# Attention values multiplied in four blocks per unit, with five buffers of probabilities

**Profiler page.** One profiled execution on the slowest core, in us unless ns is written; L12 is line 12 of the kernel. 1 busy time (PEld: TensorE's weight loads), 2 busy tenths in 40 slices (PEclk: granted clock), 3 DMA queues, 4 the chain that ended last, 5 costly groups with the idle time before them and its releaser, 6 DMA issues. The chain is left out here.

```text
span 3003.4 us, 50279 instructions
## 1 busy us (share of the span) xinstructions
PE 2638.1 (88%) x17882; PEld 1378.3 (46%) x17882; DVE 2194.2 (73%) x3458; ACT 1674.5 (56%) x3171; POOL 737.0 (25%) x912
## 2 busy tenths in 40 slices
PE   6999994899999999999999999999998892247867
PEld 3666661344444444444444444444443781135656
DVE  6989874677777777777777777777773676694156
ACT  3555550577777777777777777777777220000222
POOL 4555542122112112112112211211211110002523
PEclk9999995899999999999999999999999895556989
DMA  5888889465665565566566566566550881002587
GB/s 167 231 234 236 240 219 154 67 97 92 97 106 86 93 107 88 92 105 91 94 101 94 93 98 104 87 95 107 87 92 30 274 274 29 0 0 65 119 300 265
DMA packets 372129, 376.32 MB, mean 125 GB/s; under 512 B 44672, under 2 KB 292736, under 8 KB 371936
## 3 DMA queue, kind: packets, MB, share of 16 engines
q1 hardware_dynamic: 365552, 359.62, 58.4%
q0 software_dynamic: 6384, 14.11, 2.1%
HBM read 217.77 MB, written 154.27 MB: 124 GB/s over the span
## 5 line engine op out<-in xcount | busy, mean ns | idle before, releaser
L762 DVE TENSOR_REDUCE b_block_max<-b_sm 128x8 f32<-128x1024 f32 x1152 | 1356.8, 1219 | 394.2 <-PE b_sm L644 393.5
L735 ACT ACTIVATE b_probs<-b_st 128x512 f32<-128x512 f32 x2304 | 1262.3, 600 | 479.9 <-PE b_st L667 466.3
L667 PE MATMUL b_st<-b_qs,b_ks 99*128 99x512 bf16 (+3 forms) x3072 | 786.0, 327 | 15.6 <-DMA b_qs<-b_mrows 12.4
L626 PE MATMUL b_sm<-b_ks,b_qs 96*128 96x512 bf16 (+3 forms) x3072 | 710.6, 331 | 46.0 <-DMA b_ks<-qk_scratch 26.4
L684 PE MATMUL b_acc<-b_probs,b_vv 128*32 128x512 f32 (+3 forms) x6144 | 614.7, 495 | 1.4 <-POOL b_probs L793 1.1
L793 POOL TENSOR_SCALAR_AFFINE_SELECT b_probs<-b_probs 128x1024 f32<-128x1024 f32 (+1 forms) x320 | 293.0, 916 | 1233.5 <-ACT b_probs L735 1233.5
L667 PEld LDWEIGHTS b_st<-b_qs,b_ks 99*128 99x128 bf16 x3072 | 267.8, 97 | 514.8 <-ACT b_probs L735 330.1
L626 PEld LDWEIGHTS b_sm<-b_ks,b_qs 96*128 96x128 bf16 x3072 | 293.7, 98 | 318.5 <-DVE b_block_max L762 61.8
L644 PE MATMUL b_sm<-b_mask,b_neg_ident 128*128 128x256 bf16 (+1 forms) x1280 | 326.4, 255 | 0.0
L684 PEld LDWEIGHTS b_acc<-b_probs,b_vv 128*32 128x32 f32 x6144 | 135.3, 108 | 186.3 <-issue 157.0
L644 PEld LDWEIGHTS b_sm<-b_mask,b_neg_ident 128*128 128x128 bf16 x1280 | 125.3, 98 | 64.7 <-issue 3.1
(11 more groups left out here) (184 smaller groups left out, 2743.1 us busy)
## 6 DMA issues: line engine op xcount, KB each, us to landing
b_qs<-qk_scratch SPq DMA_DIRECT2D x384, 128.0 KB, 6.7
b_ks<-qk_scratch SPq DMA_DIRECT2D x384, 128.0 KB, 7.2
v_scratch<-a_vst SPq DMA_DIRECT2D x128, 256.0 KB, 3.5
b_vv<-v_scratch SPq DMA_DIRECT2D x64, 512.0 KB, 10.8
y_scratch<-b_yo SPq DMA_DIRECT2D x64, 512.0 KB, 12.0
qk_scratch<-a_main_parts SPq DMA_DIRECT2D x128, 192.0 KB, 3.1
qk_scratch<-a_turned_parts SPq DMA_DIRECT2D x128, 192.0 KB, 3.2
c_out_yt<-y_scratch SPq DMA_DIRECT2D x16, 1024.0 KB, 6.8
```

The costliest lines, as they stand in the source:

```text
L626: return nc.tensor.matmul(out[:, col:col + n], qs[r][0:SROWS, h, t * P:(t + 1) * P], ks[r][0:SROWS, h, first:first + n], start=start, stop ...
L667: last = nc.tensor.matmul(st[:, uses % BANKS, col:col + w], ks[r][0:MASK_TERM, h, j * P:(j + 1) * P], qs[r][0:MASK_TERM, h, 512 * (half + ...
L735: nc.scalar.activation(probs[n % PBUFS][:, h, :], st[:, uses % BANKS, :], ACT.Exp).then_inc(st_read, 1)
L762: nc.vector.tensor_reduce(to, of, AX.X, ALU.max).then_inc(sm_read, 1)
```

**Starting point.**

| what | value |
| --- | --- |
| median of 3 runs | 3004.17 us (2998.12 to 3005.7) |
| profiled execution, its own time | 3005.16 us |
| its span | 3003.4 us |
| busy share of PE, DVE, ACT, POOL | 88%, 73%, 56%, 25% |
| mean granted TensorE clock | 0.93 of full speed |
| probabilities by values (L684) | 6144 matmuls, 614.7 us busy |
| block maxima (L762) | 1152 reductions, 1356.8 us busy |
| exponentials (L735) | 2304 activations, 1262.3 us busy |

**Task.**

```python
scores = jnp.einsum('bhqd,bhkd->bhqk', q, k)
scores = jnp.where(causal, scores, -jnp.inf) / np.sqrt(HEAD_SIZE)
attn = jax.nn.softmax(scores, axis=-1)
out = jnp.einsum('bhqk,bhkd->bhqd', attn, v)
```

**Change tried.** TensorE multiplies the values at four of a unit's nine steps: those of steps 0 to 2 in step 4, of 3 and 4 in step 6, of 5 and 6 in step 8, of 7 and 8 in step 1 of the next unit. The place within the step, after the scores of head 1, stays, and so does the order of the sum. ScalarE's copies of `acc` follow the block that ends a half. `probs` has five buffers in place of four.

```diff
-PBUFS = 4
+PBUFS = 5
...
-PV_LAG = 2
+TAIL = 2
+VALUES_AT = {1: (7, 8), 4: (0, 1, 2), 6: (3, 4), 8: (5, 6)}
...
-                for n in range(ALL_STEPS + PV_LAG):
+                for n in range(ALL_STEPS + TAIL):
...
-                            if n >= PV_LAG:
-                                values(*divmod(n - PV_LAG, STEPS))
+                            of = u - (s == 1)
+                            if s in VALUES_AT and 0 <= of < UNITS:
+                                for step in VALUES_AT[s]:
+                                    values(of, step)
...
-                        if h == 2 and n >= PV_LAG:
-                            vu, vs = divmod(n - PV_LAG, STEPS)
-                            if vs in HALF_ENDS:
-                                out(vu, HALF_ENDS.index(vs))
+                        if h == 2:
+                            of = u - (s == 1)
+                            if s in VALUES_AT and VALUES_AT[s][-1] in HALF_ENDS and 0 <= of < UNITS:
+                                out(of, HALF_ENDS.index(VALUES_AT[s][-1]))
```

**Outcome.** Run time went down by 0.63%.

The changed kernel takes 2986.05 us (median of 7 runs, 2977.06 to 2990.09) against 3004.17 us: 18.1 us less, a ratio of 0.9937 with a 95% interval of 0.9921 to 0.9953. The profiled execution has a span of 2977.2 us against 3003.4, at a mean granted TensorE clock of 0.931 against 0.930. Of the seven runs of the changed kernel three took 2977 to 2980 us at a mean granted clock of 0.929 to 0.931, the profiled one among them, and four took 2986 to 2990 us at 0.926 or 0.927.

A forecast was written before the change was run, and what follows sets the result against it. The prediction took TensorE to bound attention: 1.2 + 0.76 - 1.45 = 0.5 us per unit, 33 us in 64 units, taken as 38, gave 2966 us, range 2930 to 2998.

The forecast's parts named there:

- the wait at the row maxima: TensorE's wait, put down to VectorE's reduction to row maxima in step 3, should vanish: 0.76 us per unit gained.
- Waits for ScalarE: In attention, ScalarE was said to keep up, so no loss was counted for it.
- the waits for VectorE: In gaps between value blocks, TensorE waits for late reductions: 0.27 us per two-step gap, 0.64 in the three-step, 1.45 per unit.
- The 5 us added on top: Gain raised from 33 to 38 us because the wait at the maxima may be worth somewhat more.
- TensorE sets the pace: In attention a step lasts 3.07 us, set by TensorE, while VectorE is idle 0.71 us of it.
- a turn to the values: TensorE's change from scores to values and back costs 0.24 us; removing five of nine per unit saves 1.2 us.
- Times 64 units: The net gain of 0.5 us per unit of attention was taken over 64 units, as 33 us.
- The way to slower: VectorE's and ScalarE's restart after each longer block costs 0.25 us more per gap, 64 us, giving 3030 us; slower 0.09.

**Why the direction was right and the size was not.**

The main cause of the 18 us: the four blocks save TensorE about 1.22 us per unit of 27.90 us, and new waits in the gaps between them, mostly for VectorE, take 1.24 us back. What remains is a wait of 0.43 us per unit that the change hides by the position of the blocks: VectorE's eight small reductions to row maxima now run during a long block of values. With those reductions merely spread over four groups in the kernel before, and nine turns to the values kept, the time was 2976.4 us, 0.9911 of before (0.9891 to 0.9931), against 0.9937 (0.9921 to 0.9953) for the change.

The prediction had these terms and their signs; the step that failed is the size of one of them, the wait at the row maxima. It was put at 0.76 us per unit, 49 us in 64 units, and was worth 0.43, 28 us. Waits for ScalarE, 0.23 us per unit, were put at nothing. Against both, the waits for VectorE were counted 0.46 us too dear, which by chance hid most of the two errors: the sum had 0.5 us per unit, and the trace has 0.41. The 5 us added on top, and the last units of attention, where the gain shrinks, make up most of the rest.

- **TensorE sets the pace, and a turn to the values costs 0.24 us: right.** The prediction took 0.10 us to enter and 0.14 us to leave. Nine blocks held TensorE 9.00 us per unit, four hold it 8.28, and five exits of 0.14 are 0.70; the 0.10 of entry stands the same in the changed kernel (last scores at 1504.42, values at 1504.73). With VectorE's reductions taken over half of the columns in both kernels the change gained 48.5 us, which is 0.9 us per unit by the starts of the blocks. The Trainium skill says in "TensorEngine Tiling (Array Packing)", section "Key Properties", that changing the tiling mode drains TensorE. The trace fits this in that the cost is paid per turn, 0.24 us, and not again for each step's values inside a block; here the data type changes at the same place (bf16 scores, float32 values), and no run tells the two apart.
- **VectorE gives it back in the gaps: right, too dear; and a term for ScalarE was missing.** The prediction counted that the last group of maxima in a gap must wait for the reduction two before, 1.45 us per unit, all of it for VectorE. That makes gaps of about 4.3 and 6.7 us; they are 4.21 to 4.26 and 6.48. Against the gaps of before, less the 0.43 us and the entries, the new waits are 1.24 us. Counted at the starts of matmuls, 0.99 us of them are for VectorE, in most gaps at the last two or three groups, and with halved reductions 0.94 us vanished. Another 0.23 us are for ScalarE, and 0.25 stayed with halved reductions; the prediction put this at nothing ("ScalarE keeps up") without a row.
- **The wait at the row maxima vanishes: right, and mis-sized; this step made the forecast gain too large.** The prediction read 0.76 us per unit from the total of TensorE's weight-load waits for VectorE. The gap in which it falls was 2.50 us against 2.07 in the other steps: TensorE lost 0.43 us. A weight load waits while the matmuls ahead of it still run, so its wait was an upper bound here. With the measured sizes the sum is 1.22 + 0.43 - 1.24 = 0.41 us per unit, where the trace has 27.90 - 27.49 = 0.41; 1.24 is what the gaps leave over, so the sum closes by construction, but the delays counted one by one, 0.99 + 0.23 = 1.22, support it. The prediction had 0.5.
- **Times 64 units: wrong at the end.** Over 60 units the starts of the blocks give 24.5 us, but attention as a whole ends only 20.8 us earlier (its last copy starts at 2303.50 in place of 2324.26 us). Nearly all of the difference is lost at the very end: three copies of `acc` before the last the changed kernel is 24.6 us ahead (2264.17 in place of 2288.78), at the last one 20.8. The last units have no maxima left to make, ScalarE is the busiest engine there, and the blocks lose. Two steps took 4.79 us before (values at 2292.63 and 2297.42) and take 5.22 after. ScalarE near the end of attention, first in the kernel before, then in the changed one:

```profile
2296.45 2.07 ACT L735 ACTIVATE b_probs<-b_st 128x512 f32<-128x512 f32 x4 [0.33 <-PE b_st L667]
```

```profile
2270.16 4.03 ACT L740 ACTIVATE b_probs<-b_st 128x512 f32<-128x512 f32 x8 [1.85 <-PE b_st L670]
2275.38 4.03 ACT L740 ACTIVATE b_probs<-b_st 128x512 f32<-128x512 f32 x8 [1.19 <-PE b_st L670]
```

  Before, ScalarE is idle 0.33 us in each step. After, eight exponentials are done in 4.03 us, and then ScalarE is idle for 1.19 us until the block of values has ended and the next scores are there. That is 0.43 us per two steps; the maxima end 14 steps before attention does, so some 3 us of the 3.7 us missing.
- **The 5 us added on top** ("may be worth somewhat more") had no row behind them, and pointed the wrong way.
- **The rest.** The two profiled spans differ by 26.2 us, 5.4 us of it after attention, in code that is the same. In the profiles of all six kernels that last part took 674 to 682 us, so this is put down to variation and not to the change. The 20.8 us within attention stand beside the 18.1 us of the medians. The profiled execution of the changed kernel took 2978.9 us, 7.1 us less than its median, at a mean granted clock of 0.931 where the median run had 0.926; whether the clock makes the runs differ was not tested, so the terms above are measured for the profiled execution and not for the median run.
- **The way to slower** (ScalarE and VectorE restarting 0.25 us later per gap than counted) did not come: the gaps came out at or below the count.
- **Moving the small reductions decides the sign.** With the maxima twelve groups ahead in place of ten, the changed kernel took 3043.3 us, 1.0123 of the kernel before (1.0104 to 1.0141): the small reductions then lie in the three-step gap, which grows from 6.48 to 7.34 us.

The fifth buffer alone was not tried. In neither kernel's waits does ScalarE wait for a buffer of probabilities to come free; all that it waits for by name is score matmuls (600 to 2300 us: total, times, longest; before, then after):

```profile
ACT b_probs L735 <- PE b_st L667: 429.7, 915, 1.2
```

```profile
ACT b_probs L740 <- PE b_st L670: 447.6, 308, 2.0
```

**What to carry to other kernels.**

Merging an engine's turns brings in what each turn costs only if the engines that it feeds have room: here, with two groups in flight, a long block idles VectorE, and the pause comes back as waits in the gap that follows. Compare work with time in the gap (four reductions of 1.16 us, begun 1 us late, against 4.0 us of TensorE), not over the whole unit. Look also for rare work of the feeding engine, such as a reduction once per unit: inside a long block it was free here, in a gap it cost at least its length, and spread over four groups it cost nothing that showed; spreading it is worth trying first. Size a wait by the distance between matmuls beside a step without it, not by the total of weight-load waits.

**What the runs showed of the hardware.**

Halving the columns of the 128x1024 reduction from PSUM (the first 64 of each 128) took it from 1219 to 691 ns, 0.57 and not 0.5 of the time. The eight small reductions, 165 ns each by their own durations, occupied VectorE for 0.72 us together, since consecutive ones overlap in the profile. A turn of TensorE from bf16 scores to float32 values on 32 columns and back cost 0.24 us beyond the columns, 0.10 on entry and 0.14 on exit, whether the block held one step's values or three.
